# Selective-scan stage of an eight-stage network: three moves in the issue order of TensorE and ScalarE

## What was changed

On TensorE, in the unit with w % 8 = 4, `next_b` (the B of two units on) goes ahead of `sum_states`; and `project_out` goes from before `sum_states` to behind `next_b`, with its wait for `y` kept where it was. On ScalarE, the two instructions that write `u` from the convolution's PSUM (step 4) go from ahead of unit 5's relu to behind it, between relu and the addition to `drive`. No instruction is added or removed.

```diff
--- TensorE
                         spread_c(i, w)
-                        if w == 1 and before is not None:
-                            project_out(before, LAST)
-                        elif w == U + 1:
-                            project_out(i, 0)
+                        if w % U == 4:
+                            next_b(i, w, last)
                         if w % U == 5:
                             split(less_hi, i, w, last)
+                        if w == 1 and before is not None:
+                            eng.wait_ge(y_ready, S.nth(before, LAST))
+                        elif w == U + 1:
+                            eng.wait_ge(y_ready, S.nth(i, 0))
                         if w:
                             sum_states(i, w - 1)
                         elif before is not None:
                             sum_states(before, W_LAST)
                         if w % U == 6:
                             split(less_mid, i, w, last)
-                        next_b(i, w, last)
+                        if w % U != 4:
+                            next_b(i, w, last)
+                        if w == 1 and before is not None:
+                            project_out(before, LAST)
+                        elif w == U + 1:
+                            project_out(i, 0)
                         ahead(prepare, i, w, last)
--- ScalarE
                         if w + 1 < LANES * U:
-                            start_unit(i, w + 1, (lambda: mid(*owner)) if rest and w % U == 5 else None)
+                            between = None
+                            if rest and w % U == 4:
+                                between = lambda: prepare(*owner, 4)
+                            elif rest and w % U == 5:
+                                between = lambda: mid(*owner)
+                            start_unit(i, w + 1, between)
                         elif not last:
                             start_unit(i + 1, 0)
-                        ahead(prepare, i, w, last)
+                        if (w + 1) % U != 4:
+                            ahead(prepare, i, w, last)
```

## What the kernel has to compute

```python
xz = x @ in_proj_w.T
xc, z = jnp.split(xz, 2, axis=-1)                 # 256 channels each
u = causal_conv(xc, conv_w, taps=4) + conv_b      # dense over channels
dt = jnp.clip(jax.nn.sigmoid(u @ dt_w.T + dt_b), 0.0001, 1.0)
Bm, Cm = u @ B_w.T, u @ C_w.T                     # 16 states
def step(state, inp):
    ut, dtt, bt, ct = inp
    dA = jnp.exp(jnp.clip(dtt[:, :, None] * A, -5.0, 5.0))
    dB = dtt[:, :, None] * bt[:, None, :] * ut[:, :, None]
    state = dA * state + dB + 1e-06
    y = jnp.sum(state * ct[:, None, :], axis=-1) + D * ut
    return (state, y)
...
return (y * silu(z)) @ out_w.T
```

## The kernel as it stood

| what | value |
|---|---|
| time, median of 3 | 8801.11 us (8798.95 to 8804.32) |
| profiled execution: time / span | 8805.56 us / 8803.5 us |
| whole span, busy | PE 89%, DVE 75%, ACT 64%, POOL 17% |
| scan stage, 40 to 1480 us (1440 us) | PE 1223.43, DVE 1336.43, ACT 1165.01 us busy; granted PE clock 0.91 |
| one lane of it, 602.4 to 647.2 us (44.8 us) | PE 38.25, DVE 42.01, ACT 36.75 us busy |
| PE busy within that lane | 19.71 of the 19.8 us from 627.4 to 647.2 |
| `project_out`, first start to last end | 1.89 us at 628.21 |

### Its profile

One profiled execution on the slowest core, in us unless ns is written; L12 is line 12 of the kernel. 1 busy time (PEld: TensorE's weight loads), 2 busy tenths in 40 slices (PEclk: granted clock), 3 DMA queues, 4 the chain that ended last, 5 costly groups with the idle time before them and its releaser, 6 DMA issues. The chain is left out here.

```text
span 8803.5 us, 153538 instructions
## 1 busy us (share of the span) xinstructions
PE 7819.7 (89%) x53946; PEld 5546.0 (63%) x53946; DVE 6584.6 (75%) x13236; ACT 5613.6 (64%) x10019; POOL 1519.1 (17%) x1289
## 2 busy tenths in 40 slices
PE   7888887999997888888889998688888888889998
PEld 6777666666674444444467776466666666666667
DVE  8999998777557999999954445777765666676777
ACT  7888887888346877777834443355553555527886
POOL 0000000000220000000001111244431434310002
PEclk9999998999998999999989999899999999999999
DMA  1000000000000222222220000000000000000000
GB/s 50 0 0 0 0 0 1 0 0 0 0 0 26 79 79 82 79 79 79 84 75 0 0 0 16 0 0 0 0 0 5 0 0 0 0 0 1 0 0 20
DMA packets 54723, 166.53 MB, mean 19 GB/s; under 512 B 7666, under 2 KB 31936, under 8 KB 37824
## 3 DMA queue, kind: packets, MB, share of 16 engines
q1 hardware_dynamic: 54592, 164.79, 5.2%
HBM read 156.36 MB, written 8.42 MB: 19 GB/s over the span
## 5 line engine op out<-in xcount | busy, mean ns | idle before, releaser
L965 ACT ACTIVATE l1f_hT<-l1f_pH,l1f_b 128x512 f32<-128x512 f32 x512 | 351.8, 687 | 543.0 <-PE l1f_pH L902 534.7
L469 DVE TENSOR_TENSOR_SCAN l0a_state<-l0a_decay,l0a_drive 128x1024 f32<-128x1024 f32 x256 | 584.4, 2283 | 40.5 <-ACT l0a_decay L697 40.5
L2686 POOL TENSOR_TENSOR l2t_inv<-l2t_n,minus_half 128x16 f32<-128x16 f32 x128 | 419.9, 3280 | 1032.9 <-DVE l2t_n L2585 1032.7
L1965 PEld LDWEIGHTS l1a_p<-l1a_prod,ident 128*128 128x128 f32 x4096 | 480.9, 196 | 166.7 <-DVE l1a_prod L1840 117.4
L1965 PE MATMUL l1a_p<-l1a_prod,ident 128*128 128x128 f32 x4096 | 498.6, 282 | 78.4 <-DVE l1a_prod L1840 74.0
L582 PE MATMUL l0a_pY<-l0a_prod,ident 128*128 128x256 f32 x2048 | 537.1, 410 | 0.1
L688 ACT ACTIVATE l0a_dta<-l0a_dt,l0a_a_floor,l0a_a_half 128x255 f32<-128x255 f32 x1024 | 528.0, 589 | 0.8
L910 PEld LDWEIGHTS l1f_pY<-shared,l1f_hT 128*128 128x128 f32 x4096 | 472.7, 192 | 39.2 <-issue 39.2
L831 DVE SCALAR_TENSOR_TENSOR l1f_r<-l1f_pY,l1f_gates,l1f_r 128x128 f32<-128x128 f32 x512 | 144.2, 344 | 450.8 <-PE l1f_pY L910 450.8
L910 PE MATMUL l1f_pY<-shared,l1f_hT 128*128 128x128 f32 x4096 | 476.7, 275 | 0.0
L902 PE MATMUL l1f_pH<-l1f_xT,shared 128*128 128x512 f32 x1024 | 460.7, 596 | 0.0
(11 more groups left out here) (493 smaller groups left out, 20486.7 us busy)
## 6 DMA issues: line engine op xcount, KB each, us to landing
l1a_window<-val_rows SPq DMA_DIRECT2D x128, 1024.0 KB, 4.6
val_rows<-l1a_val SPq DMA_DIRECT2D x32, 128.0 KB, 1.9
shared<-L_ffn_W SPq DMA_DIRECT2D x1, 2048.0 KB, 8.0
out<-rows SPq DMA_DIRECT2D x1, 2048.0 KB, 8.7
out<-rows SPq DMA_DIRECT2D x1, 1280.0 KB, 6.0
l0a_w_conv<-L_attn_conv_w SPq DMA_DIRECT2D x1, 1024.0 KB, 5.4
l0a_pick<-bc_pick SPq DMA_DIRECT2D x1, 1024.0 KB, 7.5
shared<-L_ffn_w SPq DMA_DIRECT2D x1, 1024.0 KB, 7.0
```

Source lines behind the costliest of these rows:

```text
L469: chain.link(eng.tensor_tensor_scan(out=state[k][:, :, :].rearrange("p g s -> p (g s)"), data0=decay[k][:, :, :].rearrange("p g s -> p (g ...
L965: eng.activation(hT[e % 2][:, c, :], pH[k % 4][:, :], ACT.Gelu, bias=b1[:, k:k + 1] if has_bias else 0.0).then_inc(h_ready, 1)
L1965: ins = eng.matmul(p4[:, t * P:(t + 1) * P], core.ident[:, :], prod[k][:, j, :], start=(k == 0 and j == 0), stop=(k == 1 and j == RUN - 1))
L2686: eng.tensor_tensor(inv[t][:, :], n2[t][:, :], core.minus_half[:, 0:2 * H], ALU.pow).then_inc(inv_ready, 1)
```

## Expected

It took a loop over VectorE's normed rows, TensorE's gapless preparation and ScalarE's decay to unit 6's scan as the bound. Only 0.25 us times 32 lanes, 8 us less the end lanes, remained: 8793 us, between 8766 and 8810.

## On the chip

About level: a run takes 0.21% less time than it did.

| | before | after |
|---|---|---|
| time, median of 12 runs each | 8799.51 us (8792.35 to 8805.85) | 8779.65 us (8778.42 to 8786.83) |
| ratio after / before | | 0.9979, 95% interval 0.997 to 0.9988 |
| span of the profiled execution | 8803.5 us | 8776.4 us |
| end of the scan stage in it | 1480.7 us | 1464.5 us |
| scan stage from 40 us: PE / DVE / ACT busy | 1223.43 / 1337.13 / 1165.01 us | 1210.99 / 1329.18 / 1167.74 us |

The kernel is 19.9 us faster. The scan stage ends 16.2 us earlier; 14.1 us of that lie between its first and its last scan.

A forecast was written before the change was run, and what follows sets the result against it.

The forecast's parts named there:

- The same: Whole kernel: outcome class of a time neither faster nor slower, chance 0.62, against 0.30 for faster and 0.08 for slower.
- The gain in units 4 and 5: VectorE's waits for decay and pB in units 4 and 5: about 1.6 us a lane, mostly taken back one unit later.
- The other way named: Scan stage: VectorE alone binds, 1.6 us less 0.6 a lane is saved, 32 us, giving 8769 us; no own chance.
- The later projection: Unit 1: VectorE's statistics wait for the projection until some 633.4, about 0.8 us, which goes into the slack.
- The way to 8821 us: Statistics' wait not absorbed, projection in TensorE's low-clock stretch: 0.6 us a lane or 20 us, 8821 us; no own chance.
- Unit 7's wait of 0.2 us: Behind unit 6's scan: last cast 0.4 us earlier, unit 7's scan loses its 0.2 us wait; 0.25 us a lane.
- The sum: Scan stage: 0.25 us times 32 lanes, 8 us, less what the first and last lanes don't have.

## Looking back

### Why the prediction was right in its mechanism and short in its size

The prediction said that most of what VectorE saves in units 4 and 5 is taken back at unit 6, that 0.25 us a lane or 8 us remain, and that the time is 8793 us, between 8766 and 8810. Measured were 8779.65 us, 19.9 us less than before (ratio 0.9979, interval 0.997 to 0.9988). The direction and the range held, but the gain was two and a half times as large. "The same" was given the chance of 0.62 with no bound in percent; the gain is 0.2%, small, and its interval lies wholly below 1. Four other kernels with ScalarE's move, and no extra work in TensorE's gapless stretch, had medians of 8782.4 to 8784.6 us, 13.1 to 15.3 us below the kernel before as measured with them, so some of the 19.9 us may be spread between runs.

**The main cause.** The gain comes from ScalarE's move alone. With only that move, unit 5's relu ahead of the two instructions that write the convolution's output, the kernel took 8783.5 us and its scan stage ended at 1464.8 us, against 1464.5 with the whole change and 1480.7 without it. With TensorE's two moves alone it took 8796.7 us, ratio 1.000. The move ends unit 5's decay earlier, so unit 5's product is there when TensorE comes to unit 6, TensorE subtracts the second part of B and C sooner (they are kept as three bf16 parts, each what the ones before it leave over), ScalarE's last cast no longer waits 0.40 us, and unit 7's scan no longer waits for its decay: from unit 6's scan to unit 7's it is 4.60 us instead of 4.88. Another 0.06 us a lane lies between the dt tanh and unit 6's scan (5.49 to 5.43 us): before, VectorE came that much later than the decay allowed, and this is all that its freed waits up to unit 5 could give at that place.

**The gain in units 4 and 5 is taken back at unit 6: right.** A lane is set by a loop: VectorE delivers the normed rows, TensorE works without a gap for 25 us up to the dt matmuls, ScalarE goes from the tanh over relu, cast and addition to unit 6's decay, VectorE scans. Unit 6's scan now waits 0.94 us on average for that decay in each of 31 lanes, 29.2 us in sum. Three runs show the loop. Putting four extra matmuls, 0.44 us together, into TensorE's gapless stretch in unit 3 made that stretch longer by the whole 0.44 us (25.13 to 25.57 us), and the kernel 8805.2 us; the same four in unit 7, where TensorE waits, left it at 8782.4 us. And moving VectorE's statistics one unit on, which removed its largest wait of 30.7 us, left 8784.6 us. The other way named, that VectorE alone binds and the time falls to 8769 us, is ruled out by the same runs and by the wait at unit 6.

By the Trainium skill's page Perfetto Trace Analysis, section Identifying the Most-Contended Engine, occupancy is to tell the bottleneck engine. Here VectorE had the highest (1329 of 1424.5 us), but with both of its large waits that could be moved nearly gone (for pB 4.3 us left of 27.9, for the projection none of 30.7) the kernel took 8784.6 us, against 8783.5 with ScalarE's move alone, whose waits for pB were still 25.3 us; the measurement decides, and what bound was a chain over three engines. The same page's Optimization Strategy, to look at the gaps and what ends them, fits only if each gap's releaser is followed on around the loop.

**The later projection costs VectorE 0.8 us, absorbed: right.** The statistics wait 0.99 us on average, 30.7 us in all, and the kernel with the projection put back ahead of the state sum took 8783.6 us, no faster. The way to 8821 us, in which the projection falls into the low-clock stretch, did not come about: behind the state sum it ran outside that stretch, in 1.06 us instead of 1.89.

**Unit 7's wait of 0.2 us is what remains: right, but slightly mis-sized.** It was counted at 0.21 to 0.25 us and brought 0.28, because a waiting instruction also loses the 0.09 us by which it otherwise overlaps its predecessor (VectorE's drive starts at 608.26 for 1.22 us and the scan at 609.39). With the 0.06 us above it is 0.34 us a lane, 10.5 us over 31 lanes instead of 8.

**The term that was missing: TensorE's clock.** The sum took TensorE's stretch as fixed. It is not: after its waits in unit 7 and before the transpose TensorE's granted clock falls to 1.2 GHz, and in some lanes it stays there for 6.8 us instead of 3.4, around the start of the stretch. Then the stretch takes 26.2 to 26.4 us instead of 24.8 to 25.1. Before the change this happened in 7 of 31 lanes, after it in 3. Four fewer at 1.2 to 1.4 us are about 5 us. With the other lanes' stretch 0.04 us longer on average (24.97 to 25.01 us without the first two lanes, 1 us in all), 10.5 + 5 - 1 = 14.5 us, and from the first scan to the last it is 14.1 us. Added up over all 31 lanes the stretch went from 782.1 to 778.3 us, 3.8 us less. The count moved with the lane's length, in one trace of each kernel: 7 in the two with a median lane of 44.9 us (before, and TensorE's moves alone), 2 or 3 in the five with 44.5, and 10 in the one with four more matmuls in the gapless stretch, 45.4.

The Trainium skill's page TensorE: Matmul & The Clock Gate, section HAM oscillation — how this bites in real kernels, describes waits between bursts of matmuls that send the next burst to the slow clock, once in every turn of a loop. This trace agrees that it comes in every turn: the granted clock falls to 0.50 twice in nearly every lane. The waits of the page's example are about 3 to 5 us; here waits of 2.2 to 3.4 us go before it, some of them shorter, and the measurement decides.

**What stays open.** The stage explains 16.2 us of the profiled pair, 2 of them an earlier first scan that is no effect of the order. Outside of it the instructions are unchanged, and yet the profiled span is 10.9 us shorter there, 7.6 us of it in the l1a stage (1793.5 and 1785.9 us). That stage alone took between 1783.5 and 1794.7 us in the eight traces of this study, with no relation to the edits (one trace for each kernel), so this part is most likely spread from run to run. How the median's 19.9 us divide beyond the stage's 14 to 16 was not settled. Why the low stretch doubles in just these lanes was not tried by itself either; only that its count goes with the lane's length, and that the long ones are those that set in earliest, was seen.

### What to carry to other kernels

Follow a wait's releaser on around the whole loop before counting it: of 68 us of waits on the busiest engine, taking away 28 for pB brought nothing, and moving two instructions of ScalarE, which mostly shifted the waits, brought 14 to 16 us. Cheap proof of a loop is to add a known piece of work to the suspected stretch and the same piece outside it. Where an engine's clock falls once per period, a change of the period by 1% can also change how many periods are hit by the longer stretch, so a term of several us belongs in the range on both sides.

### What the runs showed of the hardware that was not expected

- The low-clock stretch of TensorE at the start of a lane came in two lengths, 3.4 and 6.8 us, with a regular pattern: every fourth lane long at a median lane of 44.9 us, every eighth (in one kernel every tenth) at 44.5 us, every third at 45.4 us. The long one cost the gapless stretch 1.2 to 1.4 us. From lane to lane the low clock set in at another place, from 1.2 us before the start of the transpose to 1.3 us behind it, and in all eight traces the long ones were those that set in earliest, about 0.7 to 1.2 us before it.
- The output projection (eight matmuls with 128 columns) took 1.89 us inside the low stretch and 1.06 us outside it. Moving it out saved nothing that can be told (with it put back the kernel took 8783.6 us): the low stretch came as before, and other matmuls ran in it. The four that spread C took 1.06 us in it and 0.60 outside.
